# Expert tiles of 128 rows in place of 256 in a graph-attention and top-2 mixture-of-experts kernel

## The edit

A tile holds 128 rows in place of 256, and there are 135 of them in place of 71. A matmul of `hidden` moves 128 columns per weight load in place of 256, and there are still 48 per tile; `result` has 24 per tile in place of 48, each still 256 columns wide. A PSUM bank holds four blocks of the hidden layer of one tile in place of two, so that silu runs in two groups of four blocks in place of four groups of two, and the four banks hold two tiles' hidden layers: `hidden` of tile t waits for the silu of tile t-2 in place of t-1. Each activation of silu covers 128 elements per partition in place of 256, still 8 per tile. Each tile still has one transposed fetch, one fetch of `meta`, one copy of the token numbers, and now one indirect add in place of two.

```diff
@@ -33,7 +33,7 @@
 FT = FF // P
 TOKENS = GRAPHS * N
 TRASH = P
-TILE = 256
+TILE = 128
 SUB = TILE // P
 TILES = (2 * TOKENS) // TILE + E - 1
 REGION = TOKENS + TILE
@@ -47,6 +47,8 @@
 BATCH = 4
 COLS = BATCH * RB
 HALF = KT * FF
+GROUPS = 2
+FG = FT // GROUPS
 STAGES = 46
 
 
@@ -119,9 +121,9 @@
         nfT = [arena(KT * N).rearrange("p (k n) -> p k n", k=KT) for _ in range(2)]
         noedge = [arena(RB * N // 2, BF16).rearrange("p (r n) -> p r n", r=RB) for _ in range(2)]
         diag = [arena(RB * P).rearrange("p (j n) -> p j n", j=RB) for _ in range(2)]
-        e1_both = arena(2 * RB * N)
-        e1 = [e1_both[:, i * RB * N:(i + 1) * RB * N].rearrange("p (r n) -> p r n", r=RB) for i in range(2)]
-        e2 = [arena(RB * N).rearrange("p (r n) -> p r n", r=RB) for _ in range(2)]
+        exps_all = arena(4 * RB * N)
+        e12 = [exps_all[:, i * RB * N:(i + 1) * RB * N].rearrange("p (r n) -> p r n", r=RB) for i in range(4)]
+        e1, e2 = e12[0:2], e12[2:4]
         probsT = [arena(RB * N).rearrange("p (j n) -> p j n", j=RB) for _ in range(2)]
         x2 = [arena(RB * H).rearrange("p (r h) -> p r h", r=RB) for _ in range(2)]
 
@@ -142,7 +144,7 @@
         xTl = [t[:, KT:2 * KT, :] for t in xT]
         meta = [sb(f"meta{i}", [P, SUB, WORDS - H], F32) for i in range(2)]
         xn = [sb(f"xn{i}", [P, RB, H], F32) for i in range(2)]
-        act = [sb(f"act{i}", [P, 2, TILE], F32) for i in range(2)]
+        act = [sb(f"act{i}", [P, FG, TILE], F32) for i in range(2)]
         ysum = [sb(f"ysum{i}", [P, SUB, H], F32) for i in range(2)]
         yout = [sb(f"yout{i}", [P, SUB, H], F32) for i in range(2)]
         place_tok = [sb(f"place_tok{i}", [P, SUB], I32) for i in range(2)]
@@ -213,7 +215,7 @@
         tile_end = sb("tile_end", [P, E], F32)
         coef = sb("coef", [P, E + 1], F32)
 
-        past = e1_both[:, 0:TILES * (E + 1)].rearrange("p (t e) -> p t e", e=E + 1)
+        past = exps_all[:, 0:TILES * (E + 1)].rearrange("p (t e) -> p t e", e=E + 1)
         tile_e = sb("tile_e", [P, TILES], F32)
         tile_rank = sb("tile_rank", [P, TILES], F32)
         tile_b = sb("tile_b", [P, TILES], F32)
@@ -237,8 +239,8 @@
         b1T_ps = small[:, 256:256 + E * FT]
 
         h_ps = [bank[1], bank[2], bank[3], bank[6]]
-        h_ps = [b[:, :].rearrange("p (f n) -> p f n", f=2) for b in h_ps]
-        y_ps = [o_ps[:, i, :].rearrange("p (s h) -> p s h", s=SUB) for i in range(2)]
+        h_ps = [b[:, :].rearrange("p (f n) -> p f n", f=FG) for b in h_ps]
+        y_ps = [o_ps[:, i, 0:SUB * H].rearrange("p (s h) -> p s h", s=SUB) for i in range(2)]
 
 
         x_in = [sem(f"x_in{i}") for i in range(8)]
@@ -430,7 +432,7 @@
                 if t.within(TILES):
                     base = sp.value_load(tile_base[0:1, bass.ds(t.i, 1)], min_val=0, max_val=NULL_BASE)
                     if t.past(2):
-                        sp.wait_ge(hidden_ready, 4 * (t.i - 1))
+                        sp.wait_ge(hidden_ready, GROUPS * (t.i - 1))
                     settle(sp, "sp")
                     sp.dma_start_transpose(xT[t.slot(2)][:, :, :], rows_half[bass.ds(base, TILE), 0:2 * H])\
                         .then_inc(xT_in[t.slot(2)], 16)
@@ -490,8 +492,6 @@
             pool.wait_ge(vconst_done, 1)
             const(nc.gpsimd.iota(template[:, 0, H:H + 1].bitcast(I32), pattern=[[0, 1]], base=TOKENS,
                                  channel_multiplier=1))
-            const(nc.gpsimd.iota(template[:, 1, H:H + 1].bitcast(I32), pattern=[[0, 1]], base=TOKENS,
-                                 channel_multiplier=1))
             assert done[0] == CONSTS, done
 
             def root1(g):
@@ -559,7 +559,7 @@
             def step(t):
                 v = t.back(2)
                 if v.within(TILES):
-                    pool.wait_ge(yout_ready, 2 * (v.i + 1))
+                    pool.wait_ge(yout_ready, SUB * (v.i + 1))
                     pool.wait_ge(tok_copied, v.i + 1)
                     settle(pool, "pool")
                     for s in range(SUB):
@@ -684,14 +684,14 @@
             def silu(t):
                 if t.within(TILES):
                     e = sc.value_load(tile_expert[0:1, bass.ds(t.i, 1)], min_val=0, max_val=E - 1)
-                    for j in range(4):
-                        sc.wait_ge(hidden_ready, 4 * t.i + j + 1)
-                        if j > 1 or t.past(1):
-                            sc.wait_ge(parts_steps, 2 * (4 * t.i + j - 1))
+                    for j in range(GROUPS):
+                        sc.wait_ge(hidden_ready, GROUPS * t.i + j + 1)
+                        if t.past(1):
+                            sc.wait_ge(parts_steps, 2 * (GROUPS * t.i + j - 1))
                         settle(sc, "act")
-                        for f in range(2):
-                            ins = nc_act(act[j % 2][:, f, :], h_ps[j][:, f, :], ACT.Silu,
-                                         bias=b1T[:, bass.ds(e * FT + 2 * j + f, 1)], scale=1.0 / WSCALE)
+                        for f in range(FG):
+                            ins = nc_act(act[j][:, f, :], h_ps[GROUPS * t.slot(2) + j][:, f, :], ACT.Silu,
+                                         bias=b1T[:, bass.ds(e * FT + FG * j + f, 1)], scale=1.0 / WSCALE)
                         ins.then_inc(silu_ready, 1)
 
             def weigh(t):
@@ -700,7 +700,7 @@
                     sc.wait_ge(ysum_ready, t.i + 1)
                     sc.wait_ge(weight_steps, 2 * (t.i + 1))
                     if t.past(2):
-                        sc.wait_ge(added, 32 * (t.i - 1))
+                        sc.wait_ge(added, 16 * SUB * (t.i - 1))
                     for s in range(SUB):
                         nc_act(yout[t.slot(2)][:, s, :], ysum[t.slot(2)][:, s, :], ACT.Copy,
                                scale=place_w[t.slot(2)][:, s:s + 1]).then_inc(yout_ready, 1)
@@ -1066,12 +1066,12 @@
                     hi, lo = hid[t.slot(2)]
                     if t.past(2):
                         dve.wait_ge(y_ready, t.i - 1)
-                    for j in range(4):
-                        dve.wait_ge(silu_ready, 4 * t.i + j + 1)
-                        pair = slice(2 * j, 2 * j + 2)
-                        v.tensor_copy(hi[:, pair, :], act[j % 2][:, :, :]).then_inc(parts_steps, 1)
-                        dve.wait_ge(parts_steps, 2 * (4 * t.i + j) + 1)
-                        v.tensor_tensor(lo[:, pair, :], act[j % 2][:, :, :], hi[:, pair, :], ALU.subtract)\
+                    for j in range(GROUPS):
+                        dve.wait_ge(silu_ready, GROUPS * t.i + j + 1)
+                        group = slice(FG * j, FG * (j + 1))
+                        v.tensor_copy(hi[:, group, :], act[j][:, :, :]).then_inc(parts_steps, 1)
+                        dve.wait_ge(parts_steps, 2 * (GROUPS * t.i + j) + 1)
+                        v.tensor_tensor(lo[:, group, :], act[j][:, :, :], hi[:, group, :], ALU.subtract)\
                             .then_inc(parts_steps, 1)
 
             def sum_up(t):
@@ -1080,7 +1080,7 @@
                     e = dve.value_load(tile_expert[0:1, bass.ds(t.i, 1)], min_val=0, max_val=E - 1)
                     dve.wait_ge(y_ready, t.i + 1)
                     if t.past(2):
-                        dve.wait_ge(yout_ready, 2 * (t.i - 1))
+                        dve.wait_ge(yout_ready, SUB * (t.i - 1))
                     v.scalar_tensor_tensor(out=ysum[t.slot(2)][:, :, :], in0=y_ps[t.slot(2)], scalar=1.0 / WSCALE,
                                            in1=b2_sb[:, bass.ds(e, 1), :].to_broadcast((P, SUB, H)),
                                            op0=ALU.mult, op1=ALU.add).then_inc(ysum_ready, 1)
@@ -1235,16 +1235,16 @@
                     pe.wait_ge(xT_in[t.slot(2)], 16 * (t.turn(2) + 1))
                     if isinstance(t.i, int) and t.i < E:
                         pe.wait_ge(w_lo, 2 * t.i + 1)
-                    for j in range(4):
-                        if t.past(1):
-                            pe.wait_ge(silu_ready, 4 * (t.i - 1) + j + 1)
+                    for j in range(GROUPS):
+                        if t.past(2):
+                            pe.wait_ge(silu_ready, GROUPS * (t.i - 2) + j + 1)
                         settle(pe, "pe")
-                        for f in (2 * j, 2 * j + 1):
+                        for f in range(FG * j, FG * (j + 1)):
                             n = 0
                             for k in range(KT):
                                 for part, xT in ((0, xTh), (0, xTl), (1, xTh)):
                                     at = (part * HALF + k * FF + f * P)
-                                    ins = mm(h_ps[j][:, f % 2, :], W[:, bass.ds(e * (4 * HALF) + at, P)],
+                                    ins = mm(h_ps[GROUPS * t.slot(2) + j][:, f % FG, :], W[:, bass.ds(e * (4 * HALF) + at, P)],
                                              xT[t.slot(2)][:, k, :], start=(n == 0), stop=(n == 5))
                                     n += 1
                         ins.then_inc(hidden_ready, 1)
```

(4 more changed lines are left out.)

## The computation

```python
def gnn(node_features, adjacency_matrix, attn_w_src, attn_w_dst, attn_b):
    s_src = einsum('bnh,h->bn', node_features, attn_w_src)
    s_dst = einsum('bnh,h->bn', node_features, attn_w_dst)
    scores = s_src[:, :, None] + s_dst[:, None, :] + attn_b[0]
    scores = leaky_relu(scores, negative_slope=0.2)
    adj = adjacency_matrix.astype(float32) + eye(N)[None]
    attn = softmax(where(adj == 0, -inf, scores), axis=-1)
    return einsum('bij,bjh->bih', attn, node_features)

def ffn(x, Wg, bg, W1, b1, W2, b2):
    logits = x @ Wg + bg
    w, idx = top_k(logits, 2)
    w = softmax(w, axis=-1)
    h = silu(einsum('bsh,ehf->ebsf', x, W1) + b1[:, None, None, :])
    y = einsum('ebsf,efh->ebsh', h, W2) + b2[:, None, None, :]
    comb = einsum('bske,bsk->ebs', one_hot(idx, 8), w)
    return einsum('ebsh,ebs->bsh', y, comb)

x = x + gnn(layernorm(x), adj, ...)
x = x + ffn(layernorm(x), Wg, bg, W1, b1, W2, b2)
```

## Baseline

| | |
|---|---|
| time, median of 3 | 1113.03 us (1110.45 to 1113.86) |
| the profiled execution | 1108.34 us |
| its span | 1106.5 us |
| PE (TensorE matmul) busy | 987.8 us, 89% |
| DVE (VectorE) busy | 652.6 us, 59% |
| ACT (ScalarE) busy | 508.3 us, 46% |
| POOL (GpSimd) busy | 466.0 us, 42% |
| first and last expert matmul of TensorE | about 329 and 1089 us |

### Its profile

One profiled execution on the slowest core, in us unless ns is written; L12 is line 12 of the kernel. 1 busy time (PEld: TensorE's weight loads), 2 busy tenths in 40 slices (PEclk: granted clock), 3 DMA queues, 4 the chain that ended last, 5 costly groups with the idle time before them and its releaser, 6 DMA issues.

```text
span 1106.5 us, 31171 instructions
## 1 busy us (share of the span) xinstructions
PE 987.8 (89%) x8241; PEld 855.4 (77%) x8258; DVE 652.6 (59%) x1788; ACT 508.3 (46%) x1123; POOL 466.0 (42%) x496
## 2 busy tenths in 40 slices
PE   4898998896119989999999999999999999999993
PEld 3777776775108878888888888888888888888883
DVE  4798998986707774554554545545455454554551
ACT  2687776775315653343343433434334344343340
POOL 3336777778851333333333333333333333333332
PEclk9899998997559999999999999999999999999997
DMA  5444555534565853433333333333433433333332
GB/s 188 159 128 126 187 161 169 160 122 154 189 203 154 193 121 45 57 53 50 51 53 48 52 53 43 53 52 48 53 54 45 57 53 43 54 44 55 53 37 26
DMA packets 161604, 100.77 MB, mean 91 GB/s; under 512 B 101840, under 2 KB 155280, under 8 KB 161424
## 3 DMA queue, kind: packets, MB, share of 16 engines
q1 hardware_dynamic: 134960, 64.50, 23.6%
q0 software_dynamic: 26592, 35.67, 18.9%
HBM read 34.95 MB, written 46.57 MB: 74 GB/s over the span
## 4 chain that ended last, share of the span: by engine, by line
PE 68%; DVE 10%; issue 9%; POOL 6%; ACT 3%; DMA 2%; ACTq 1%; DVEq 1%; SPq 0%; POOLq 0%; another core or an unknown queue 0%
PE o_ps L1267 32%; PE bank L1247 28%; POOL expert_rows L538 5%; PE o_ps L1138 3%; PE bank L1152 2%; DVE row_region L1074 1%; PE bank L1164 1%; DMA out_dram<-yout,place_tok 1%; DVE row_region L1072 1%; DVE ysum L1084 1%; PE bank L1198 1%; DVE row_region L869 1%; ACT W L661 1%; DVE stat L761 1%; ACT act L693 1%
## 5 line engine op out<-in xcount | busy, mean ns | idle before, releaser
L1247 PE MATMUL bank<-xT,W 128*128 128x256 f16 x3408 | 386.2, 274 | 43.5 <-DMA xT<-expert_rows 40.9
L1247 PEld LDWEIGHTS bank<-xT,W 128*128 x3408 | 333.9, 98 | 84.7 <-issue 44.4
L1267 PE MATMUL o_ps<-W,row_region 128*128 x3408 | 383.8, 273 | 4.4 <-issue 0.9
L566 POOL DMA_INDIRECT out_dram<-yout,place_tok x142 | 239.4, 1686 | 331.1 <-DMA out_dram<-yout,place_tok 246.2
L1267 PEld LDWEIGHTS o_ps<-W,row_region 128*128 128x128 f16 x3408 | 330.5, 98 | 51.8 <-issue 13.8
L693 ACT ACTIVATE act<-bank,b1T 128x256 f32<-128x256 f32 x568 | 232.3, 470 | 89.7 <-DVE row_region L1074 46.2
L705 ACT ACTIVATE yout<-ysum,place_w 128x256 f32<-128x256 f32 x142 | 64.4, 500 | 364.9 <-DVE ysum L1084 299.7
L1072 DVE CAST row_region<-act 128x512 f16<-128x512 f32 x284 | 122.8, 432 | 164.1 <-ACT act L693 163.3
L1074 DVE TENSOR_TENSOR row_region<-act,row_region 128x512 f16<-128x512 f32 x284 | 196.7, 693 | 9.8
L1084 DVE SCALAR_TENSOR_TENSOR ysum<-o_ps,b_sb 128x512 f32<-128x512 f32 x71 | 49.0, 691 | 181.1 <-PE o_ps L1267 179.8
L538 POOL DMA_INDIRECT expert_rows<-row_region,slot x128 | 137.8, 1077 | 41.4 <-issue 37.1
(11 more groups left out here) (131 smaller groups left out, 727.3 us busy)
## 6 DMA issues: line engine op xcount, KB each, us to landing
stage<-in_L_ffn_W_dram SPq DMA_DIRECT2D x16, 1024.0 KB, 5.8
W<-in_x_dram SPq DMA_DIRECT2D x32, 256.0 KB, 3.0
W<-in_adj_dram SPq DMA_DIRECT2D x32, 256.0 KB, 4.2
out_dram<-W SPq DMA_DIRECT2D x16, 256.0 KB, 3.2
out_dram<-x SPq DMA_DIRECT2D x16, 256.0 KB, 3.2
expert_rows<-template SPq DMA_DIRECT2D x9, 260.0 KB, 2.6
out_dram<-yout,place_tok POOLq DMA_INDIRECT x142, 4.1
expert_rows<-row_region,slot POOLq DMA_INDIRECT x128, 3.7
```

Of the source, the lines that this page charges most:

```text
L566: nc.gpsimd.indirect_dma_start(out, bass.IndirectOffsetOnAxis(ap=place_tok[v.slot(2)][:, s:s + 1], axis=0), yout[v.slot(2)][:, s, :], None ...
L1247: ins = mm(h_ps[j][:, f % 2, :], W[:, bass.ds(e * (4 * HALF) + at, P)], xT[t.slot(2)][:, k, :], start=(n == 0), stop=(n == 5))
L1267: ins = mm(y_ps[t.slot(2)][:, s, :], src[:, f, s * P:(s + 1) * P], W[:, bass.ds(e * (4 * HALF) + at, H)], start=(n == 0), stop=(n == 3 * F ...
```

## Expected

The prediction took GpSimd's serial adds to bound the kernel: 16 us more there, 5 us more for expert weights, 10 us less tail, about 11 us more, 1124 us. It predicted 1122 us, range 1090 to 1160.

## On the chip

The edit cost 34.5% of the run time.

The kernel after takes 1497.01 us against 1113.44 us before, a ratio of 1.345 (95% interval 1.341 to 1.349): slower by 384 us. The profiled execution has a span of 1497.0 us.

A forecast was written before the change was run, and what follows sets the result against it.

The forecast's parts named there:

- Step 1: Expert stage, TensorE alone: 5.4 to 5.5 us a tile, 729 to 743 us for 135, gaining 10 to 25 us.
- Step 2: Expert stage, GpSimd's serial adds set the pace: 5.7 us a tile, 770 us for 135 against 754, 16 us more.
- Step 3: Expert stage: loading the weights of five experts must fit into eight tiles of half the length, some 5 us more.
- Step 4: Tail of the kernel: fewer adds in a row than the four before, 10 us less.
- The other side: Landing takes less than the mean, GpSimd stays below TensorE's 5.45 us, time about 1090 us; faster, chance 0.25.
- the rivals: Competing explanations in the follow-up experiments, about the first layer's 83 ns a matmul and 0.77 us idle; no chances given.

## Review

### Why the prediction was wrong

**The main cause.** Halving the tile halved the columns of each matmul of the first layer, but not the work of TensorE's sequencer: it forms 32 weight addresses per tile for that layer, each at 124 ns, and loads the expert number twice per tile. Three matmuls of 256 columns took 328 ns and covered two such operations, 248 ns; three of 128 columns need 168 ns and don't. The first layer took 4.42 us a tile in place of 2.7, and because the sequencer had no lead left, its loads and waits between the layers stood open, 0.77 us ahead of the second layer and 0.4 to 0.8 behind it. A tile of 128 rows took 8.5 us where half a tile of 256 had taken 5.3; from the first to the last expert matmul it was 1152 us in place of 760, and that is the loss. Shown by this: with the first layer's weights at fixed addresses (those of one expert, so that the values are wrong) and the same number of matmuls and loads, each matmul took 56 ns in place of 83 and the kernel 1217.0 us in place of 1497.0.

**Step 1, TensorE alone would take 5.4 to 5.5 us a tile.** This is the step that failed. It took the pace of matmuls of 128 columns from their width, on the condition that the weight load hides behind them. The load did hide. What the step left out was the instruction stream: the sum has no term for the sequencer's register operations, which the page's busy rows don't hold, and so it put 2.7 us where 4.42 were measured, and no idle time around the second layer where there was about 1.2 us. The figure itself was right for the array: with fixed addresses in both layers and the silu moved ahead of the gate weight, a tile took 5.44 us.

**Step 2, GpSimd becomes the pacemaker at 5.7 us a tile.** It never came to that. GpSimd waited 525 us for ScalarE's output in the changed kernel. The sum was near all the same: where the other limits were gone, it went from add to add in 5.44 us. The step added 1.14 us for the copy and the start of the next add to a mean of 4.70 us per add (5.84 us in all, not 5.75), and that mean already held part of such a start: in the kernel before, an add took 5.06 us up to a second add behind it and 4.24 us up to the copy. It came to its own pace only in the kernel from which the other limits had been taken.

**A limit that the forecast hadn't seen.** Without address operations the tile still took 6.3 us, because VectorE's bias add of tile t-2, ScalarE's gate weight of t-2, the silu of t and the split of t follow each other in the order of the program, 6.3 us per tile; at 10.6 us a tile nothing of it was seen. Moving the silu ahead of the gate weight took the kernel with fixed addresses from 1213.5 to 1104.9 us. In the changed kernel as it stands it had room within TensorE's 8.5 us.

**Step 3, the weights of the last experts cost 5 us more in the first eight tiles.** They didn't: between the starts of the second layer of the first and of the ninth tile it was 71.9 us, 3.8 us more than eight later tiles take, but in the kernel before it was 88.4 us, already 3.3 us more than eight of its later tiles. **Step 4, a tail 10 us shorter:** from the last expert matmul to the end it was 9.7 us in place of 17.6, 8 us less.

**The other side.** The way in which the kernel would have been faster had the adds of GpSimd below TensorE's 5.45 us and the time at 1090 us. With fixed addresses in both layers and the silu ahead of the gate weight it was 1104.9 us against 1112.8, one execution each. A gain of 0.7% is not clear of the spread of the kernel before, 1108 to 1117 us apart from one execution of 1126, so that the smaller tile breaks even there, as far as these times tell. The new order with addresses from registers wasn't run.

**What the rivals said.** That a load with a matmul of 128 columns can't go faster than 83 ns fell in two ways: the 56 ns above, and the kernel of 256 rows with 32 of a tile's 48 first-layer matmuls cut into two of 128 columns each, under the same addresses, which stayed at 1.0023 times the time of before (0.9997 to 1.0048). That the idle time ahead of the second layer is a wait for VectorE, as its releaser in the profile says, fell with the second layer at fixed addresses and without its expert load: the idle time there went to 0.0 us and the kernel to 1230.9 us. The split that the profile names is besides that of a later tile than the one the second layer needs.

### What to carry to other kernels

Before making matmuls shorter, count what the sequencer does per matmul, not only what the array does: look for register operations on the line (the page leaves them out) and measure their distance in the trace. Here two weight addresses from a register cost 248 ns, hidden at three matmuls of 256 columns and in the open at three of 128; cut tiles so that one address serves more columns, not fewer. And when tiles get smaller, follow each round of dependent steps on the other engines once: its steps can shrink less than the tile does (the silu of a tile kept ScalarE busy for 3.3 us at 256 rows and 2.3 at 128, and the load of the expert number stays as long), and it can become a limit of its own though no engine in it is full.

### What the runs showed of the hardware that was not expected

- A register operation of TensorE's sequencer is recorded with 46 ns and takes 124 ns of its time; where each matmul of 256 columns had one and the sequencer had no lead left, they too started 124 ns apart in place of 109.
- Loading an expert number and making it an address takes TensorE's sequencer about 1 us between two matmuls (706.56 to 707.54 us) when it has no lead; in the kernel before, where the same load starts 1.9 us ahead of the first layer's first matmul (689.3 and 691.3 us), TensorE doesn't wait.
- A releaser can be wrong when the time before an instruction is the sequencer's: 93 us put down to VectorE vanished when the sequencer's work was taken away and VectorE's stayed.
- Pairs of weight load and matmul of 128 columns run at 56 ns each, in groups of 48.
